# A gate's SiLU moved from slot 58 to slot 30 of each chunk in a fused Mamba and feed-forward layer

**Profiler page.** How to read it: one execution, slowest core, us unless ns; L and a number is a source line. 1 busy time by engine, 2 the same in 40 slices (tenths; PEclk the granted TensorE clock), 3 DMA queues, 4 the chain that set the end, 5 groups by cost and what they waited for, 6 DMA issues and landing times.

```text
span 8947.2 us, 108351 instructions
## 1 busy us (share of the span) xinstructions
PE 7033.3 (79%) x32552; PEld 4394.3 (49%) x32552; DVE 7982.4 (89%) x9948; ACT 5727.5 (64%) x8532; POOL 6922.9 (77%) x6468
## 2 busy tenths in 40 slices
PE   5777778878778788787877778787787887788786
PEld 4444445545445445444544445454454554445444
DVE  5998998998998998989989989989989989899896
ACT  1666666666666666666666666666666666666664
POOL 1787877877877877778877878878778777787776
PEclk7899999999999999999999999999999999999998
DMA  5111111111111111111111111111111111111111
GB/s 177 40 39 48 43 41 46 46 41 46 43 41 46 41 46 46 38 46 48 39 46 43 41 48 44 41 46 43 41 48 42 42 46 38 46 48 38 46 41 31
DMA packets 415259, 415.10 MB, mean 46 GB/s; under 512 B 280642, under 2 KB 347587, under 8 KB 414676
## 3 DMA queue, kind: packets, MB, share of 16 engines
q1 hardware_dynamic: 414676, 408.16, 14.9%
HBM read 372.45 MB, written 35.65 MB: 46 GB/s over the span
## 4 chain that ended last, share of the span: by engine, by line
PE 36%; DVE 27%; issue 20%; ACT 13%; POOL 3%; DVEq 1%; DMA 1%; SPq 0%; POOLq 0%; ACTq 0%
DVE h L1047 12%; PE ps L498 10%; DVE y L1060 8%; PE ps L563 4%; PE ps L506 4%; ACT ps L748 3%; PE ps L482 3%; PE ps L550 3%; ACT hs L757 3%; PE ps L530 3%; POOL dbu L880 2%; PE ps L464 2%; DVE ps L1034 2%; DVE st L1092 2%; PE ps L454 2%
## 5 line engine op out<-in xcount | busy, mean ns | idle before, releaser
L880 POOL TENSOR_TENSOR dbu<-du,bb 128x512 f32<-128x512 f32 x4096 | 5164.4, 1275 | 1380.3 <-DVE h L1047 1370.9
L1047 DVE TENSOR_TENSOR_SCAN h<-ps,carry,dbu 128x512 f32<-128x512 f32 x3072 | 3863.7, 1272 | 377.0 <-ACT ps L748 367.0
L498 PE MATMUL ps<-cst,h 128*128 128x128 f32 x16384 | 2723.0, 293 | 1743.3 <-ACT hs L757 1071.1
L748 ACT ACTIVATE ps<-delta,a_neg 128x512 f32<-128x512 f32 x4096 | 2805.8, 688 | 1841.3 <-DVE h L1047 1834.5
L498 PEld LDWEIGHTS ps<-cst,h 128*128 128x128 f32 x16384 | 1985.6, 149 | 3515.6 <-ACT hs L757 1508.5
L1060 DVE SCALAR_TENSOR_TENSOR y<-ps,cs,y 128x512 f32<-128x512 f32 x2880 | 2103.0, 730 | 232.7 <-PE ps L498 223.9
L1047 DVE TENSOR_TENSOR_SCAN h<-ps,dbu 128x512 f32<-128x512 f32 x1024 | 1225.1, 1211 | 166.9 <-ACT ps L748 165.5
L454 PE MATMUL ps<-xn,w_in 128*128 128x512 f32 x2048 | 1151.6, 647 | 8.2 <-DVE v L1034 6.3
L506 PE MATMUL ps<-hs,cst 128*128 128x512 f32 x2048 | 1057.9, 598 | 0.0
L757 ACT ACTIVATE hs<-ps,cs 128x512 f32<-128x512 f32 x1024 | 688.2, 672 | 11.4 <-PE ps L498 11.4
L550 PE MATMUL ps<-h,w_f 128*128 128x512 f32 x1024 | 567.7, 639 | 0.9 <-ACT h L782 0.9
(11 more groups left out here) (102 smaller groups left out, 7421.1 us busy)
## 6 DMA issues: line engine op xcount, KB each, us to landing
bb<-b_rows SPq DMA_DIRECT2D x512, 512.0 KB, 3.7
xt<-in_x SPq DMA_DIRECT2D x64, 512.0 KB, 4.1
xw<-in_x SPq DMA_DIRECT2D x128, 256.0 KB, 5.2
out<-xt SPq DMA_DIRECT2D x128, 256.0 KB, 3.5
u<-in_x SPq DMA_DIRECT2D x8, 2048.0 KB, 9.2
sz<-in_x SPq DMA_DIRECT2D x8, 2048.0 KB, 9.7
b_rows<-xd SPq DMA_DIRECT2D x64, 32.0 KB, 3.8
w_in<-in_win_t SPq DMA_DIRECT2D x1, 1024.0 KB
```

What stands on the lines that cost most here:

```text
L498: mm = pe.transpose(turned_bank(n, q)[:, j * P:(j + 1) * P], state(c, n)[:, j, q * P:(q + 1) * P], ident)
L748: act.activation(decay_bank(s), delta[:, par(c), j, :], ACT.Exp, scale=a_neg[:, j, n:n + 1]).then_inc(da_set, 1)
L880: pool.tensor_tensor(dbu[:, n % 2, j, :], du[:, j, :], bb[:, g % 2, r, :], ALU.mult).then_inc(dbu_set, 1)
L1047: dve.tensor_tensor_scan(state(c, n)[:, j, :], decay_bank(s), dbu[:, n % 2, j, :], 0.0 if at_start(c) else carry[:, n, j:j + 1], ALU.mult, ...
```

**Timings so far.**

- time of the profiled execution: 8948.96 us
- span of that execution in the trace: 8947.2 us
- DVE busy: 7982.4 us, 89%
- PE busy (matmuls): 7033.3 us, 79%
- POOL busy: 6922.9 us, 77%
- ACT busy: 5727.5 us, 64%
- ACT, SiLU of the gate (L714): 64 times, 1916 ns each
- ACT, table loads at L712 and at L715: 64 times each, 1283 ns each
- idle time of DVE ahead of its scans (L1047), mostly until a decay of ACT (L748): 377.0 us and 166.9 us

**Task.**

```python
xz = x @ in_proj_w.T + in_proj_b
xi, z = jnp.split(xz, 2, axis=-1)
xc = causal_depthwise_conv(xi, conv_w) + conv_b        # 4 taps
xi = jax.nn.silu(xc)                                   # "silu_u"
dt, B, C = split(xi @ x_proj_w.T)
delta = jax.nn.softplus(dt @ dt_proj_w.T + dt_proj_b)
def step(h, inp):                                      # over the 2048 tokens, 512 x 16 states
    d_t, B_t, C_t, u_t = inp
    h = jnp.exp(d_t[..., None] * A) * h + (d_t * u_t)[..., None] * B_t[:, None, :]
    return (h, jnp.einsum('bdn,bn->bd', h, C_t))
...
y = y + xi * Dp
y = y * jax.nn.silu(z)                                 # "silu_z", the gate
return y @ out_proj_w.T
```

**Modification.** The call `silu_z(c)` moves on ACT from slot 58 to slot 30. There it comes ahead of `silu_u` (slot 35), which counts on the same semaphore, so the two readers of `silu_u`'s result, the `x_proj` matmuls and GpSimd's `input_step`, now wait for the second count of a chunk in place of the first.

```diff
             def x_proj(c, j):
 
                 if j == 0:
-                    wait(pe, silu_set, c, 2, 1)
+                    wait(pe, silu_set, c, 2, 2)
...
                 if s in (22, 24, 26, 28): keep_z(c, (s - 22) // 2)
+                if s == 30: silu_z(c)
                 if s == 35: silu_u(c)
                 if s == 42: keep_xd(c)
                 if s in (44, 46, 48, 50): keep_dt(c, (s - 44) // 2)
                 if s == 51: softplus(c)
                 if s == 53: keep_c(c)
-                if s == 58: silu_z(c)
...
             def input_step(c, j):
 
                 wait(pool, sp_set, c, 1, 1)
-                wait(pool, silu_set, c, 2, 1)
+                wait(pool, silu_set, c, 2, 2)
```

**Forecast.** The prediction took TensorE to set the pace at slot 58 and VectorE to be the busier engine at slot 30. Losing 1.7 us and regaining 0.3 us in 63 periods adds 88 us to 8948.5: about 9035 us, range 8960 to 9075.

**After the run.** The edit cost 1.1% of the run time.

The changed kernel takes 9046.53 us (median of 4 runs, 9044.16 to 9055.78) against 8947.02 us for the kernel before (4 runs): a ratio of 1.0113 with a 95% interval of 1.0095 to 1.0130, or 99.5 us more.

The account below looks back on a forecast made before the run.

Parts of the forecast that it names:

- ACT's pause moves, 4.53 us long: The gate's SiLU and its two table loads hold ACT for 4.53 us; the change adds no work, only moves this pause.
- At slot 58 TensorE sets the pace and hides it; the change gets back 0.3 us a period: Slot 58: TensorE, busy all 4.60 us, hides the pause; removing it returns 0.3 us a chunk, at most 2.18 us.
- At slot 30 VectorE loses 1.7 us: Slot 30: the decay behind the pause ends at about 4063.0, the scan started at 4061.32; VectorE loses about 1.7 us.
- Nothing behind it gives the loss back: Behind slot 30: slot 35's SiLU waits in ACT's queue on VectorE's scans and moves back too; the 1.7 us stay lost.
- neither with room: Slot 30: VectorE busy 8.82 us and TensorE 8.78 us of the 9.00 us window, so neither has room.
- The sum, (1.7 - 0.3) x 63 = 88 us, and 9035 us: Whole kernel: 1.4 us lost in each of 63 periods, 88 us on 8948.5 us, about 9035 us.
- The chance of 0.78 for slower: Whole kernel: chance 0.78 that the change makes it slower by over 0.2%.
- the rival, that VectorE's 2.18 us at slot 58 lie on the path: Slot 58: VectorE's idle 2.18 us lies on the path; 0.5 us gained a period, about 8920 us; faster by over 0.2%: 0.12.

**Why the prediction was right.**

The main cause of the 99.5 us: ACT's pause for the gate's SiLU (4.53 us with its two table loads) went from a stretch where TensorE sets the pace, where it cost nothing, to slot 30, where VectorE has 2.8 us of room for it (the pause would begin at 4057.8 us, and the decay behind it had to start by 4060.6 us for the scan at 4061.3 us). The stretch between slots 28 and 35 became 1.85 us longer, from 10.96 to 12.81 us, in every period and at a full granted clock in both kernels. Three measurements show the cause: with the pause at slot 58 simply taken away, the kernel of before took 8937.68 us against 8941.81 us (no change within the interval); with the operation at slot 30 shortened from 4.5 to 1.9 us the changed kernel took 8938.62 us; and the trace of the changed kernel shows slot 35 reached 1.72 us later, as a mean of 57 periods, and the next period 1.80 us later.

Point by point:

- *ACT's pause moves, 4.53 us long.* Right: 4.52 us at the new place (4098.79 to 4103.31). The Trainium skill, "ScalarE: Activation LUTs", section "What ACT_TABLE_LOAD costs", gives 1283 ns for a load, as the trace does, but adds about 1380 ns of draining to each switch of sets. The trace doesn't show that part: the SiLU starts 1.30 us after the load before it, and that load starts 0.70 us after a decay that takes 0.69 us.
- *At slot 58 TensorE sets the pace and hides it; the change gets back 0.3 us a period.* The mechanism was right, the term a little too large: it got back nothing (-0.16 us from slot 53 to slot 3 of the next period as a mean, and 27.56 us in both kernels in the periods where the granted clock stayed at 1.00). VectorE's idle time of 2.18 us behind the pause turned into one of 2.09 us behind TensorE. That TensorE is the reason was tested: with 4.2 us of its matmuls left out, the same move of the SiLU made that stretch 1.54 us shorter (2.41 us at a granted clock of 1.00). This term, 0.3 us a period or 19 us in all, is the part of the sum that was too hopeful.
- *At slot 30 VectorE loses 1.7 us.* Right: 1.75 us in the chunk shown; slot 35 comes 1.72 us later in the mean. The sum was the end of the pause plus one decay (4063.0) less the scan's start (4061.3).
- *Nothing behind it gives the loss back.* Right: 1.64 us are left at slot 51 and 1.80 us at the end. The way given, that the SiLU of slot 35 moves back with VectorE's scans, is what the traces show: the idle time of VectorE and TensorE behind that second pause keeps nearly its length. VectorE's is 1.58 us before and 1.44 us after, TensorE's 3.78 and 3.96 us (rows below). The second pause isn't needed for it either: with that pause cut from 4.5 to 1.9 us in both kernels, slot 35 is still reached 1.70 us later. The whole difference is 232.9 us there, some 107 us from these 1.70 us; the rest goes with a lower granted clock between slots 38 and 56.
- *At slot 30 "neither with room", read from two busy shares.* This was argued loosely. VectorE at 8.82 and TensorE at 8.78 of 9.00 us don't tell which has slack, and TensorE was just as busy at slot 58, where the pause was free. What tells is what comes next: behind slot 30 VectorE goes on without a wait until ACT's next pause, and there TensorE stands idle for longer than VectorE (3.78 against 1.58 us); behind slot 58 TensorE goes on without a wait, and it is VectorE that waits.
- *The sum, (1.7 - 0.3) x 63 = 88 us, and 9035 us.* Near, for the reason given, and too small by the 0.3 us. In the traces a period grew by 1.75 us (`keep_y` of the last period lies 105.9 us later, that of the first 4.1 us earlier: 110.0 us over 63 intervals), which is the 1.7 us with nothing taken off. That the measured 99.5 us come nearer to 88 us than these 110.0 us is in part luck: the 4.1 us at the start come from a stretch ahead of the moved call, which was already 6.4 us earlier in the trace of after, and the profiled execution of after was 9.3 us above its median. The chance of 0.78 for slower was well placed; the rival, that VectorE's 2.18 us at slot 58 lie on the path, was worth 0 us.

The rows of VectorE and of TensorE behind ACT's second pause, in each fence first before, then after:

```profile
4071.60 1.22 DVE L1047 TENSOR_TENSOR_SCAN h<-ps,dbu 128x512 f32<-128x512 f32 x1 [1.58 <-ACT ps L748]
...
4114.30 1.22 DVE L1047 TENSOR_TENSOR_SCAN h<-ps,dbu 128x512 f32<-128x512 f32 x1 [1.44 <-ACT ps L748]
```

```profile
4073.44 1.12 PE L498 MATMUL ps<-cst,h 128*128 128x128 f32 x4 [3.78 <-ACT hs L757]
...
4116.14 1.11 PE L498 MATMUL ps<-cst,h 128*128 128x128 f32 x4 [3.96 <-ACT hs L757]
```

**What to carry to other kernels.**

Price a pause of an engine off the critical path by the room at its place: how long until the next thing that it owes is needed, less the pause. At slot 30 the room was 2.8 us: a pause of 1.9 us cost nothing, and one of 4.5 us cost 1.7 us. And an idle time that names your engine is worth taking away only where the engine behind it isn't already late: look whether, right behind the stretch, the idling engine waits for a third one; if it does, the wait changes its name and the time stays, as the 2.18 us until ACT here became 2.09 us until TensorE.

Where two kernels are granted different clocks, compare a stretch in the periods in which its clock was the same. Here that turned a worth of 1.54 us into 2.41 us, and showed that 232.9 us were not all due to the pause.

**What the runs showed of the hardware that was not expected.**

TensorE's granted clock differs between kernels that give it the same matmuls. It was 0.941 over the whole execution before and 0.955 after, 0.942 with the pause at slot 58 taken away and also with the one at slot 30 shortened, and, with the pause at slot 35 cut, 0.946 with the SiLU at slot 58 and 0.927 with it at slot 30. In that last pair it goes with a difference of 232.9 us where the pause alone accounts for some 107 us. With the lighter feed-forward product it was 0.927 with the SiLU at slot 58 and 0.950 with it at slot 30. The two levels are 1.2 and 2.4 GHz, and the page's digit is a mean of both: a transpose group of four took 0.60 us in most rows and 1.11 us right behind the 3.96 us of idle time at slot 37.

It also differs from period to period of one kernel, and what that costs depends on the stretch. In the kernel before, slots 38 to 56 took 33.57 us in the 15 periods with a granted clock of 1.00 and 36.47 us in the 42 others (mean clock 0.92): nearly the whole of the lost clock came out as time. Between slots 8 and 28 the mean clock was 0.93 before and 0.98 after, and the stretch was only 0.13 us shorter after. So a mean clock over a whole execution doesn't tell which kernel is faster: the changed kernel had the higher one and was the slower. Which arrangement of idle times is answered with a lower clock stays open.
